# Four seams of a vision tower on one core: first images on another queue, an earlier tile look-up, base rows loaded tile by tile, and a last sum shared by two engines

**Profile.** The page is one execution under the profiler, slowest core; times in us unless marked ns, Lnnn a source line. Parts: engine busy times, 40 slices in busy tenths (PEclk is TensorE's granted clock), DMA queues, the critical chain, the costliest instruction groups (busy, mean ns, idle before and its releaser), DMA issues. The chain is left out here.

```text
span 5407.4 us, 97745 instructions
## 1 busy us (share of the span) xinstructions
PE 4453.5 (82%) x38160; PEld 2967.4 (55%) x38160; DVE 3015.4 (56%) x8402; ACT 1765.2 (33%) x3774; POOL 1864.1 (34%) x1952
## 2 busy tenths in 40 slices
PE   4798888888798888889888888988769968885892
PEld 2454555555455544555455455555469956664782
DVE  2455555545555555555555555555434468885677
ACT  1222232223222222323222232332135556663441
POOL 1122222222322222222222222222145558886573
PEclk8778787877877787777878778787789988997996
DMA  6223121413312131422212142230035532221665
GB/s 137 35 62 75 28 72 28 93 21 79 76 29 73 28 80 26 87 60 43 75 28 74 26 93 55 48 78 7 4 127 166 166 115 84 79 65 51 207 198 193
DMA packets 248158, 414.80 MB, mean 77 GB/s; under 512 B 39852, under 2 KB 147262, under 8 KB 247678
## 3 DMA queue, kind: packets, MB, share of 16 engines
q1 hardware_dynamic: 191294, 337.91, 26.0%
q0 software_dynamic: 39168, 56.80, 3.4%
q10 hardware_dynamic: 17216, 13.49, 0.8%
HBM read 216.74 MB, written 191.24 MB: 75 GB/s over the span
## 5 line engine op out<-in xcount | busy, mean ns | idle before, releaser
L777 ACT ACTIVATE shared<-ps 99x396 f32<-99x396 f32 (+1 forms) x1472 | 662.1, 500 | 1501.1 <-PE ps L616 863.7
L1071 POOL TENSOR_TENSOR rs<-eps,neg_half 99x4 f32<-99x4 f32 (+1 forms) x224 | 371.7, 1660 | 1868.2 <-DVE eps L874 1867.2
L1228 POOL DMA_INDIRECT done_rows<-m_o,m_to_row x456 | 446.9, 980 | 308.9 <-DVE m_o L1400 189.0
L934 DVE TENSOR_REDUCE mp<-ps 99x4 f32<-99x788 f32 x512 | 468.9, 972 | 126.7 <-PE ps L616 125.3
L1285 PEld LDWEIGHTS ps<-m_wt,m_g 128*128 128x128 f32 x2736 | 370.6, 191 | 46.1 <-DVE m_g L1392 9.3
L1285 PE MATMUL ps<-m_wt,m_g 128*128 128x128 f32 x2736 | 378.6, 275 | 1.2 <-DVE m_g L1392 0.6
L616 PE MATMUL ps<-kst,qst 64*99 64x198 f32 x2048 | 256.3, 369 | 144.2 <-DVE mp L934 95.6
L659 PE MATMUL ps<-shared,vp 99*32 99x198 f32 (+1 forms) x4096 | 348.9, 421 | 17.8 <-ACT shared L777 17.8
L1010 DVE TENSOR_TENSOR shared<-ps,w_decay 99x396 f32<-99x396 f32 (+1 forms) x512 | 211.1, 462 | 253.8 <-PE ps L748 253.3
L304 POOL DMA_INDIRECT slot_rows<-xn_row,slot x256 | 255.5, 998 | 217.2 <-DVE slot L298 147.3
L616 PE MATMUL ps<-qst,kst 64*99 64x198 f32 x2048 | 317.3, 350 | 14.4 <-ACT shared L777 10.1
(11 more groups left out here) (271 smaller groups left out, 9099.7 us busy)
## 6 DMA issues: line engine op xcount, KB each, us to landing
slot_rows<-blank SPq DMA_DIRECT2D x256, 412.5 KB
img<-x_dram SPq DMA_DIRECT2D x192, 196.0 KB
img<-x_dram SPq DMA_DIRECT2D x192, 189.0 KB
m_wt<-WM_dram SPq DMA_DIRECT2D x57, 578.0 KB
m_xrow<-slot_rows SPq DMA_DIRECT2D x114, 264.0 KB, 3.7
m_wt<-WM_dram SPq DMA_DIRECT2D x57, 450.0 KB, 3.3
b_back<-done_rows SPq DMA_DIRECT2D x64, 198.0 KB
c_back<-done_rows SPq DMA_DIRECT2D x64, 198.0 KB
```

What stands on the lines that cost most here:

```text
L777: act.activation(dst, src, func, bias=bias, scale=scale).then_inc(done, 1)
L934: dve.tensor_reduce(m, ps[0:C, at:at + 2, 0:2 * TP].rearrange("p n (h t) -> p n h t", h=2)[:, :, :, 0:T], AX.X, ALU.max, negate=True).then ...
L1071: pool.tensor_tensor(lane.rs[:, 0:4 * groups], lane.eps[:, 0:4 * groups], neg_half[:, 0:4 * groups], ALU.pow).then_inc(lane.rsqrt, 1)
L1228: pool.indirect_dma_start(done_rows, bass.IndirectOffsetOnAxis(ap=to_row[:, j, c:c + 1], axis=0), o[:, j % OUT_RING, c, :], None)\
```

**Timings so far.**

| what | value |
|---|---|
| median of 3 runs | 5414.32 us (5408.1 to 5417.1) |
| profiled execution: its time, its span | 5409.32 us, 5407.4 us |
| busy: TensorE, VectorE, ScalarE, GpSimd | 82%, 56%, 33%, 34% |
| mean granted TensorE clock (1 is full) | 0.819 |
| granted clock, 3300 to 3950 us (end of the tower) | 0.78 |
| first matmul of the tower | 44.64 us |
| first row load of the second mixture | 4993.73 us |
| second mixture, 5060 to 5100 us | TensorE busy 39.88 of 40 us, clock 1.00, DMA share 0.62 |
| last sum: first load, last row of VectorE begins | 5328.94 us, 5403.51 us |
| last sum, 5330 to 5407 us | VectorE busy 68.52 of 77 us, DMA share 0.74 |

**Computes.**

```python
h = _L0_tok_ref(x, ...)                       # patches of 16, two blocks of attention and gated MLP
h = h + _L0_attn_ref(_layernorm(h), ...)      # retention
h = h + _L0_ffn_ref(_layernorm(h), ...)       # mixture of experts, below
h = h + _L1_attn_ref(_layernorm(h), ...)      # attention
h = h + _L1_ffn_ref(_layernorm(h), ...)       # second mixture of experts
return h

# a mixture: two of 8 experts for each token, and their weighted sum
top_w, sel = jax.lax.top_k(x @ router_w + router_b, 2)
top_w = jax.nn.softmax(top_w, axis=-1)
tok_w = jnp.zeros((T, E)).at[jnp.arange(T)[:, None], sel].add(top_w)
for Wgu, bgu, Wd, bd, w_e in experts:
    gate, up = jnp.split(x @ Wgu + bgu, 2, axis=-1)
    acc = acc + (((up + 1.0) * quick_gelu(gate)) @ Wd + bd) * w_e[:, None]
```

**Patch.** Four things are changed. (1) In the set-up the 12 loads of the first images are issued by ScalarE's queue as soon as the image buffer is cleared, and VectorE packs four of the eight pieces, GpSimd the other four. (2) The look-up of the first mixture's tiles becomes a function that VectorE runs at the end of the tower's last body, after the last count of rows; the second mixture keeps its look-up in a block of its own. (3) The base rows are loaded by SyncE, one pair with each tile from tile 4 on, and no longer by ScalarE before the first tile. (4) In the last sum ScalarE scales the second result in place, VectorE forms the half sum as before and then adds all 512 columns in one instruction, and SyncE issues loads and stores alike.

```diff
+
+
+
+        tile_at_w, tile_at_x = (sb(n, [D, 2, MTILES], I32) for n in ("tile_at_w", "tile_at_x"))
+        tiles_expert, half_apart = sb("tiles_expert", [D, 2, MTILES]), sb("half_apart", [D, ROW_GROUP])
+        lookings = [ctx.enter_context(nc.semaphore(f"looked{m}")) for m in range(2)]
+
+        def search_buffers(sbs):
+            many, square = [D, MTILES, EXPERTS], [D, EXPERTS, EXPERTS]
+            s = Picker()
+            s.count, s.tile_n, s.tile_at = (sbs(n, [D, EXPERTS]) for n in ("count", "tile_n", "tile_at"))
+            s.base, s.base_step, s.end_step = (sbs(n, [D, EXPERTS]) for n in ("base", "base_step", "end_step"))
+            s.over, s.ahead = sbs("over", [D, EXPERTS, STARTS]), sbs("ahead", square)
+            s.since, s.base_term, s.end_term = (sbs(n, many) for n in ("since", "base_term", "end_term"))
+            s.expert, s.place, s.end = (sbs(n, [D, MTILES]) for n in ("expert", "place", "end"))
+            return s
+
+        def look_up(dve, s, m):
+            many, square = [D, MTILES, EXPERTS], [D, EXPERTS, EXPERTS]
+            first, tile_no, looked = small["first"][:, :], small["tile_no"][:, :], lookings[m]
+            dve.memset(half_apart[:, :], 1.0 * HALF)
+
+            dve.tensor_tensor(s.count[:, :], carry[:, :], first, ALU.subtract).then_inc(looked, 1)
+            dve.wait_ge(looked, 1)
+            dve.tensor_tensor(s.over[:, :, :], s.count[:, :].unsqueeze(2).to_broadcast([D, EXPERTS, STARTS]),
+                              small["thresholds"][:, :].unsqueeze(1).to_broadcast([D, EXPERTS, STARTS]),
+                              ALU.is_gt).then_inc(looked, 1)
+            dve.wait_ge(looked, 2)
...
+            dve.tensor_reduce(s.place[:, :], s.base_term[:, :, :], AX.X, ALU.add).then_inc(looked, 1)
+            dve.wait_ge(looked, 11)
+            dve.tensor_reduce(s.end[:, :], s.end_term[:, :, :], AX.X, ALU.add).then_inc(looked, 1)
+            dve.wait_ge(looked, 12)
+            dve.tensor_copy(tile_at_w[:, m, :], s.expert[:, :]).then_inc(looked, 1)
+            dve.wait_ge(looked, 13)
+            dve.scalar_tensor_tensor(out=s.place[:, :], in0=tile_no, scalar=1.0 * TILE, in1=s.place[:, :],
+                                     op0=ALU.mult, op1=ALU.add).then_inc(looked, 1)
+            dve.wait_ge(looked, 16)
+            dve.tensor_tensor(s.end[:, :], s.place[:, :], s.end[:, :], ALU.is_lt).then_inc(looked, 1)
+            dve.tensor_scalar(s.place[:, :], s.place[:, :], 1.0 / ROW_GROUP, -1.0 * GROUPS, ALU.mult, ALU.add)\
+                .then_inc(looked, 1)
+            dve.wait_ge(looked, 18)
+            dve.tensor_tensor(s.place[:, :], s.place[:, :], s.end[:, :], ALU.mult).then_inc(looked, 1)
+            dve.wait_ge(looked, 19)
+            dve.tensor_scalar(tile_at_x[:, m, :], s.place[:, :], 1.0 * GROUPS, None, ALU.add).then_inc(looked, 1)

         with ExitStack() as phase:
             def sba(name, shape, dt=F32):
+            def pack_piece(engine, px):
+
+                return engine.tensor_copy(packed[:, px, :].rearrange("p (b i j) -> p (b i) j", b=2, i=SIDE),
                                         img[:, :, :, px::PATCH].rearrange("p b i j -> p (b i) j"))

             with nc.Block(no_gpsimd_drain=True) as block:
@@ -409,8 +484,6 @@
                         sp.dma_start(small[name][:], w[name]).then_inc(loaded, 16)
                     for name in TOWER:
                         sp.dma_start(big[name][:], w[name]).then_inc(loaded, 16)
-                    sp.wait_ge(preset, 1)
-                    load_images(sp, 0)
                     sp.wait_ge(loaded, 16 * (len(SMALL) + len(TOWER)))
                     sp.wait_ge(img_loaded, 192)

@@ -433,9 +506,14 @@
                     dve.tensor_copy(place[:, :, :].rearrange("p k d -> p (k d)"), small["place"][:, :])
                     dve.tensor_copy(ones[:, :], small["ones"][:, :])
                     dve.tensor_copy(carry[:, :], small["first"][:, :])
+                    dve.wait_ge(img_loaded, 192)
+                    for px in range(PACKS // 2):
+                        pack_piece(dve, px)

                 @block.scalar
                 def _(act):
+                    act.wait_ge(preset, 1)
+                    load_images(act, 0)

                     act.wait_ge(preset, 3)
                     for m in range(2):
@@ -452,13 +530,13 @@
                         pool.memset(lane.rv2[:], 0.0)
                         pool.memset(lane.vp[:], 1.0)
                     pool.wait_ge(img_loaded, 192)
-                    for px in range(PACKS):
+                    for px in range(PACKS // 2, PACKS):
                         pack_piece(pool, px)

             clear(nc, sems)
             nc.all_engine_barrier()

-            def body(turns, plan, tails, pair_next, blank_next=None):
+            def body(turns, plan, tails, pair_next, blank_next=None, search=None):

@@ -1060,6 +1138,10 @@
                         walk(order, {"norm": norm, "embed": embed, "qkv": qkv, "maxima": maxima, "heads": heads, "proj": proj,
                                      "ff": ff, "ret_in": ret_in, "ret_qk": ret_qk, "ret": ret, "ret_out": ret_out,
                                      "tail": tail})
+                        if search is not None:
+
+                            dve.wait_ge(pick.carried, sum(t is not None for t in tails))
+                            look_up(dve, search, 0)

                     @block.gpsimd
                     def _(pool):
@@ -1109,7 +1191,7 @@
             with nc.Fori(0, PAIRS // 2 - 2) as i:
                 body(TURNS["loop"], both, (2 * i, 2 * i + 1), (2 * i + 4, 2 * i + 3), i + 1)
             body(TURNS["loop"], both, (PAIRS - 4, PAIRS - 3), (None, PAIRS - 1), BODIES - 1)
-            body(TURNS["last"], ((), (1,)), (PAIRS - 2, PAIRS - 1), (None, None))
+            body(TURNS["last"], ((), (1,)), (PAIRS - 2, PAIRS - 1), (None, None), search=search_buffers(lambda name, shape, dt=F32: sba('look_' + name, shape, dt)))


         def mixture(m):
@@ -1127,10 +1209,8 @@
                     sems.append(phase.enter_context(nc.semaphore(f"m{m}_{name}")))
                     return sems[-1]

-                at_w, at_x = sbm("at_w", [D, MTILES], I32), sbm("at_x", [D, MTILES], I32)
                 wt, xrow = sbm("wt", [D, RING, width]), sbm("xrow", [D, RING, ROW_GROUP, ROW])
-                half_apart = sbm("half_apart", [D, ROW_GROUP])
...
-                looked, second, routed = sem("looked"), sem("second"), sem("routed")
-
-                with ExitStack() as search:
...
-                        @block.vector
-                        def _(dve):
-                            dve.memset(half_apart[:, :], 1.0 * HALF)
-
-                            dve.tensor_tensor(count[:, :], carry[:, :], first, ALU.subtract).then_inc(looked, 1)
-                            dve.wait_ge(looked, 1)
...
+                second, routed = sem("second"), sem("routed")
+
+                if m:
+                    with ExitStack() as searching:
+                        search = search_buffers(lambda name, shape, dt=F32: searching.enter_context(
+                            nc.sbuf_tensor("second_" + name, shape, dt)))
+                        with nc.Block(no_gpsimd_drain=True) as block:
+                            @block.vector
+                            def _(dve):
+                                look_up(dve, search, 1)

                 with nc.Block(no_gpsimd_drain=True) as block:
@@ -1241,13 +1259,16 @@
                             if j >= RING:
                                 sp.wait_ge(x_turn, j - RING + 1)
                                 sp.wait_ge(routed, j - RING + 1)
-                            at = sp.value_load(at_x[0:1, j:j + 1], min_val=0, max_val=GROUPS)
+                            at = sp.value_load(tile_at_x[0:1, m, j:j + 1], min_val=0, max_val=GROUPS)
                             sp.dma_start(xrow[:, j % RING, :, :].rearrange("p r d -> p (r d)"), slot_groups[m][bass.ds(at, D), :])\
                                 .then_inc(x_in[j % RING], 16)
                             if j >= RING:
                                 sp.wait_ge(o_kept, j - RING + 1)
-                            at = sp.value_load(at_w[0:1, j:j + 1], min_val=0, max_val=(EXPERTS - 1) * D)
+                            at = sp.value_load(tile_at_w[0:1, m, j:j + 1], min_val=0, max_val=(EXPERTS - 1) * D)
                             sp.dma_start(wt[:, j % RING, :], weights[bass.ds(at, D), :]).then_inc(w_in[j % RING], 16)
+                            p = j - RING
+                            if m and 0 <= p < PAIRS:
+                                sp.dma_start(h2_all[:, p, :], h2_rows[rows_of(p), :]).then_inc(h2_in, 16)

                     @block.tensor
                     def _(pe):
@@ -1333,9 +1354,6 @@
                                 act.activation(gate[:, n // 2, :], ps[:, 2 + n, :], ACT.Gelu_apprx_sigmoid, bias=bias)\
                                     .then_inc(gate_done, 1)

-                        if m:
```

(83 more changed lines are left out.)

28 lines of the change are left out of this document (added).

**Estimate beforehand.** It took the tower as bound by TensorE and untouched, and the changed places as serial stretches around long stages. 20.5 + 7.5 + 6.5 + 5 = 39.5 us off gave 5375 us, range 5363 to 5390.

**Outcome.** The edit saved 0.6% of the run time.

| | before | changed |
|---|---|---|
| median, 20 runs each | 5404.36 us (5385.4 to 5424.88) | 5383.37 us (5337.8 to 5398.57) |
| ratio changed / before | | 0.994, 95% interval 0.9923 to 0.9957 |
| profiled execution: its span | 5407.4 us | 5384.6 us |
| busy: TensorE, VectorE, ScalarE, GpSimd | 82%, 56%, 33%, 34% | 83%, 56%, 34%, 34% |

The changed kernel is faster by 0.4 to 0.8%. By the ratio that is about 32 us, while the two medians differ by 21.0 us; the four changed places themselves sum to 32 us in the two traces (0.2 at the first matmul, 7.0 in the look-up, 23.1 in the second mixture, 1.8 in the last sum). The last column is the first experiment, which has the base rows' part of the change alone.

A forecast was written before the change was run, and what follows sets the result against it.

The forecast's parts named there:

- the two large terms: Base rows of the second mixture, about 20.5 us less, and first look-up, 7.5 us less.
- both small terms: Start of the kernel, 6.5 us less, and last sum, 5 us less.
- the base rows: Second mixture's head: without ScalarE's 32 issues before its first tile, about 20.5 us less, nothing given back.
- The look-up: Before the first mixture's first load: 7.9 us move under GpSimd's last eight scatters, counted as 7.5 us less.
- The set-up: Kernel start: shared packing saves about 3 us, earlier images about 3.5 us, together 6.5 us.
- The last sum: Kernel end: VectorE could save 14 us in all, but DMA share and one issuing queue leave 5 us.
- The rival: Tower's granted clock 1% lower, some 40 us over 3900 us, last sum slowed, end at 5428 us; slower 0.02.

The follow-up runs named there:

- the first experiment: The kernel before with only the base rows loaded tile by tile by SyncE: 5390.53 us against 5410.97 us, ratio 0.9956 (0.994 to 0.9971).

**Why the time fell within the predicted range, and which terms missed.**

The changed kernel took 5383.37 us (median of 20 runs) against 5404.36 us, ratio 0.994 with an interval of 0.9923 to 0.9957. The prediction was 5375 us in a range of 5363 to 5390 us, worked out as 39.5 us taken off the 5414.32 us of its first three runs. By the ratio it was about 32 us, by the medians 21.0 us. The direction and the two large terms held; both small terms, 11.5 us together, missed. That 5383 us lies so near to 5375 us is in part luck: the median of 20 runs of the kernel before is 10 us below that of its first three, and from there the same sum gives 5364.9 us, 18 us under the measured time.

**Main cause: the base rows.** The kernel before let ScalarE issue 32 loads of base rows, which only the last sum reads, ahead of its first tile of the second mixture. Loading them tile by tile by SyncE, and nothing else, gave a ratio of 0.9956 (0.994 to 0.9971) by itself, about 24 us (20.4 us by the medians), and cut the mixture's stretch from first row load to last scatter from 331.7 to 309.7 us (308.6 us with the whole change). The prediction put this term at 20.5 us, from the time at which ScalarE reached its first weights; that part measured 21.5 us (26.5 us after the first row load before, 5.0 us after it in the changed kernel). It was right that nothing would be given back: TensorE was busy for 69.97 of 70 us with the loads beside it. What the prediction did not say is that the stretch's 23.1 us have two causes. In one run with the same 32 loads issued at the head by GpSimd's idle queue the stretch was 318.4 us: 13 us of the gain is ScalarE, which no longer sits issuing. The other 10 us go with the DMA engines being filled in front of the first tiles: their share was 0.96 to 0.98 for 20 us, ScalarE got its first weights 8.7 us after the first row load in place of 5.0 us, and TensorE had gaps until 50 us after it. GpSimd, which had issued its last load 6 us before it had a result to scatter, did not cause them.

**The look-up.** The prediction had 7.5 us for moving it under the last eight scatters. From the last slot numbers to the first load it measured 21.35 us before (21.33 us with the base rows alone) and 14.33 us after: 7.0 us. VectorE now ends the look-up 3.4 us before GpSimd issues its last scatter. The prediction had the mechanism and the size.

**The set-up missed: 6.5 us forecast, nothing measured.** The first matmul came at 44.6 and 45.7 us in the two traces with the old set-up and at 44.4, 45.4 and 45.5 us in the three with the new one. Two steps failed: that images sent early would land 3.5 us earlier and nothing else would move, and that sharing the packing would save 3 us. In the changed kernel the images landed at 36.78 us, 1.3 us earlier (36.8 to 38.3 us in the four traces with early images, 38.0 and 39.1 us in the two with the old set-up), and the last weights at 40.35 us, where VectorE had been released by them at 24.57 us before: with both under way at once the weights came 15.8 us later and the images hardly sooner. VectorE packs only after its work on the weights, so its share of the packing began at 41.54 us, and the stores of blank rows were issued at 40.56 us. With the images early and all eight pieces left to GpSimd the first matmul came at 45.19 us, no later than the 44.4 to 45.5 us of the runs with shared packing. Nor would the sharing alone have been worth the 3 us forecast: in two runs with the images behind the weights, VectorE and GpSimd packing at once took 3.7 and 4.4 us for four pieces each, against 1.67 and 3.15 us apart, and the time from landing to the first matmul shrank by 1.9 us, from 6.6 to 4.7 us. The time of both at once, 4.4 us, is close to the sum of the two alone, 4.8 us, so they hardly overlap. The Trainium skill, page "GPSIMD Engine Reference", section "1. Specifications", names this: GpSimd shares its SBUF interfaces with VectorE, with contention when VectorE works in a mode that uses two ports or reads two SBUF inputs. These traces agree so far as the copies slow each other; they don't show VectorE's mode. In those same two runs the images landed at 41.5 and 42.2 us, against 38.0 and 39.1 us in the two runs with the set-up of before and the same order of loads. That is not explained, and it leaves open what early images are worth by themselves: with the packing shared, the first matmul came at 46.2 and 46.9 us with the images behind the weights and at 44.4 to 45.5 us with them early. Both parts together gave nothing over the kernel before.

**The last sum missed: 5 us forecast, 0 to 1.7 us measured.** It took 78.5 us before and 76.7 us changed, but 76.8 us too in the run that had the old last sum, so the gain can't be told from nothing. The step that failed was the reading of the DMA share: at 0.74 it was taken for room, a pace of 1.8 us a pair at best. The transfers were the limit. In the steady stretch the pace stayed at 2.2 us a pair with eight slots in place of four (76.1 us in all), with the stores on ScalarE's queue (77.4 us), and with eight slots and the arithmetic cut to one addition of 0.69 us a pair (75.2 us); it fell to 1.83 us, VectorE's own time, only when half of the loads were taken out (64.4 us). The rate was 274 GB/s at a share of 0.78 in both kernels' steady stretch. So VectorE's 2.1 us a pair before (the prediction read 2.2 us) had stood right beside a transfer limit of 2.2 us. A sign of this stood in the kernel before: from 5008 to 5018 us, while base rows were loaded and nothing else was issued or computed, the share was 0.72 at 264 GB/s, and these loads have 99 rows of 2 KB like those of the last sum. The Trainium skill, page "DMA: Bandwidth & Descriptors", section "Why a DMA increments its semaphore by 16 and not by 1", says why a mean share can stay under 1 there: a transfer runs on the largest number of engines up to 16 that divides the slowest dimension of both its sides, and by that rule 99 rows use 11 of the 16 engines and 98 rows 14. An estimate from that page of the Trainium skill: 11 of 16 is a share of 0.69 if all were alike, and 14 of 16 is 0.88. The measured 0.72 of the base rows alone lies near the first, and the 0.78 of the last sum, where one store in two has 98 rows, between the two, which agrees in kind; no run here changed the number of rows, so it is not shown, and neither is what else may cap the transfers. The Trainium skill, page "DMA: Bandwidth & Descriptors", section "Issuing engines are not separate DMA queues", says that all issuers end at the same 16 engines; the run with the stores moved to another queue agrees (77.4 us against 76.7 us).

**The rival.** The prediction feared that the tower would be slowed by the clock. The tower did take 13.6 us more in the profiled run of the change than in that of before (3911.1 and 3897.5 us). But the run with only the base rows changed had the set-up and tower of before and took 3911.2 us, and the run with the changed set-up and GpSimd issuing the base rows took 3898.3 us; the granted clock of the tower was 0.79 in both kernels. So it is spread between executions, not the change.

**What to carry to other kernels.**

Look at what an engine's queue issues ahead of its first piece of work in a stage, and for whom: loads needed only later belong under the tiles, where the DMA engines have room. Before sharing arithmetic over engines in a load-compute-store loop, ask whether the rate of the transfers changes when the arithmetic shrinks; a mean DMA share of 0.78 that stays put at a steady GB/s can be full, and a share of 0.75 need not be: here it went with 223 GB/s and no waits. The test is to take transfers out and see whether the pace moves. And an earlier transfer is only a gain if what it delays, here the weights, isn't waited for by the same stage.

**What was not expected of the hardware.**

- The DMA engines moved 273 to 274 GB/s at a mean share of 0.78 in the last sum, whatever the issuer of the stores, the slots or the arithmetic, while the second mixture's head, with base rows among rows and weights of 128 partitions (issued by GpSimd), reached 312 GB/s at 0.98. With half of the loads gone the share still was 0.75, at 223 GB/s.
- An engine's queue can be held by its own issues: 32 loads of 198 KB issued back to back took ScalarE's queue 26.8 us and GpSimd's 17.7 us, 0.84 and 0.55 us each, where SyncE needs about 0.4 us for one of them between tiles.
- Four copies of 128 x 392 on VectorE took 1.67 us alone and 3.69 us beside four like them on GpSimd, whose own went from 3.15 to 4.36 us.
- Images and weights together, from two queues, moved less in the set-up than weights alone from one: from 7 to 19.5 us the share was 1.04 at 125 GB/s, against 0.74 at 217 GB/s. The images come in rows of 896 bytes; whether this or the second queue did it was not tested.
